# Attention on one core: the value products of two quads in one block

### Which function is being tuned?

```python
q = _gelu(jnp.concatenate([q_c, q_r], axis=-1)).reshape(b, s, H, HD).transpose(0, 2, 1, 3)
k = _gelu(jnp.concatenate([k_c, k_r], axis=-1)).reshape(b, s, H, HD).transpose(0, 2, 1, 3)
scale = 1.0 / math.sqrt(HD)
scores = jnp.einsum('bhqd,bhkd->bhqk', q, k) * scale
causal = jnp.triu(jnp.ones((s, s), dtype=bool), k=1)
scores = jnp.where(causal[None, None], -jnp.inf, scores)
attn = jax.nn.softmax(scores, axis=-1)
out = jnp.einsum('bhqk,bhkd->bhqd', attn, v)
```

### What was edited?

Before, the plan puts one `pv` event, that of quad n - 2, behind the scores of every quad n. Now it puts none behind the scores of an even quad, and those of quads n - 3 and n - 2, one behind the other, behind the scores of an odd quad. A pending `o_turn` comes behind the first of the two, and the last tile of a block is always the second of two. The weights by which the max events are spread follow: an even quad is weighted by its scores alone, and each value product has a constant of 225 in place of 350.

```diff
-LAG = 2
...
+    def returning(n):
+        return [q for q in ((n - 3, n - 2) if n % 2 else ()) if q >= 0 or carried]
+
     def weight(n):
-        back = 0.0 if n < LAG and not carried else 4 * width_of(n - LAG) * 0.46 + 350.0
+        back = sum(4 * width_of(q) * 0.46 + 225.0 for q in returning(n))
         ahead = 4 * width_of(n) / 2.4 if with_scores else 0.0
         return back + ahead
...
         order += turns
-        if n >= LAG or carried:
-            i, j = QUADS[(n - LAG) % NQ]
-            i -= NQB if n < LAG else 0
-            order.append(("pv", n - LAG))
+        for q in returning(n):
+            i, j = QUADS[q % NQ]
+            i -= NQB if q < 0 else 0
+            order.append(("pv", q))
             if turn_o is not None:
                 order.append(("o_turn", turn_o))
                 turn_o = None
```

### Where does the old version spend its time?

How to read it: one execution, slowest core, us unless ns; L and a number is a source line. 1 busy time by engine, 2 the same in 40 slices (tenths; PEclk the granted TensorE clock), 3 DMA queues, 4 the chain that set the end, 5 groups by cost and what they waited for, 6 DMA issues and landing times.

```text
span 1513.6 us, 24672 instructions
## 1 busy us (share of the span) xinstructions
PE 1246.1 (82%) x7952; PEld 661.6 (44%) x7952; DVE 1006.5 (67%) x2744; ACT 713.8 (47%) x1111; POOL 276.5 (18%) x352
## 2 busy tenths in 40 slices
PE   6556388855899999989989989999999998678265
PEld 5546234423444444434434434444434433458265
DVE  6635244545878977878878877877878770147354
ACT  2211265620156656656656656656656678122011
POOL 5734345540000000000000000000000000337444
PEclk9998688875579998999989989998989999985577
DMA  9354256786160080080070160160160000740453
GB/s 314 80 136 135 78 167 222 222 202 145 22 97 9 1 123 6 2 122 6 13 111 6 19 105 6 19 105 6 24 101 6 5 8 5 197 140 12 116 138 92
DMA packets 114300, 125.66 MB, mean 83 GB/s; under 512 B 50714, under 2 KB 85471, under 8 KB 109896
## 3 DMA queue, kind: packets, MB, share of 16 engines
q1 hardware_dynamic: 105320, 122.39, 35.6%
q0 software_dynamic: 8864, 1.81, 0.7%
HBM read 83.68 MB, written 69.25 MB: 101 GB/s over the span
## 4 chain that ended last, share of the span: by engine, by line
PE 43%; DMA 21%; issue 12%; DVE 12%; POOL 4%; ACT 3%; SPq 3%; POOLq 1%; DVEq 0%; ACTq 0%
PE psum L1122 14%; PE psum L1079 13%; DMA att_d<-ob 10%; PE psum L1101 6%; DVE pmax L1390 5%; DMA xs<-xr_d 3%; DVE unread_max L1392 2%; DMA att<-att_d 2%; POOL xr_d L744 2%; DMA ks<-k_d 2%; DMA x_d<-yt,xs 1%; DMA out_dram<-yt,xs 1%; PE psum L1108 1%; PE psum L964 1%; PE psum L1046 1%
## 5 line engine op out<-in xcount | busy, mean ns | idle before, releaser
L919 ACT ACTIVATE prob<-psum 128x1024 f32<-128x1024 f32 (+3 forms) x640 | 541.2, 896 | 312.1 <-PE psum L1101 191.6
L1390 DVE TENSOR_REDUCE pmax<-psum 128x1 f32<-128x512 f32 x768 | 488.5, 684 | 60.2 <-PE psum L1079 57.3
L1079 PE MATMUL psum<-ks,qs 48*128 48x512 f32 (+3 forms) x1280 | 471.6, 488 | 62.9 <-DMA ks<-k_d 25.0
L1079 PEld LDWEIGHTS psum<-ks,qs 48*128 48x128 f32 x1280 | 209.4, 200 | 385.2 <-DVE pmax L1390 191.4
L1101 PE MATMUL psum<-qs,ks 50*128 50x512 f32 (+3 forms) x1280 | 325.8, 414 | 10.5 <-ACT prob L919 9.8
L1122 PE MATMUL psum<-prob,vg 128*32 128x512 f32 (+3 forms) x2560 | 320.3, 575 | 0.0
L1392 DVE CUSTOM_DVE_ANT_0 unread_max<-psum,mask_q 128x128 bf16<-128x128 f32 (+3 forms) x512 | 231.0, 485 | 59.3 <-PE psum L1079 57.6
L1101 PEld LDWEIGHTS psum<-qs,ks 50*128 50x128 f32 x1280 | 171.4, 197 | 39.1 <-ACT prob L919 34.4
L806 POOL TENSOR_TENSOR mhl<-nmax,mhl 128x16 f32<-128x16 f32 x32 | 7.0, 220 | 902.9 <-DVE mhl L1402 902.9
L1007 PE MATMUL psum<-ident,xs 128*128 128x128 f32 x156 | 40.9, 354 | 90.2 <-DMA xs<-xr_d 88.7
L870 ACT CAST xnT<-psum 128x256 fp32r<-128x256 f32 x78 | 29.1, 373 | 172.4 <-PE psum L1007 172.4
(11 more groups left out here) (132 smaller groups left out, 1090.7 us busy)
## 6 DMA issues: line engine op xcount, KB each, us to landing
xs<-xr_d SPq DMA_DIRECT2D x78, 256.5 KB, 2.9
qs<-q_d SPq DMA_DIRECT2D x48, 256.0 KB, 9.1
ks<-k_d SPq DMA_DIRECT2D x48, 256.0 KB, 19.8
xt<-x_d SPq DMA_DIRECT2D x64, 128.0 KB, 3.4
v_d<-vt SPq DMA_DIRECT2D x32, 256.0 KB, 3.1
q_d<-part SPq DMA_DIRECT2D x32, 256.0 KB, 2.7
k_d<-part SPq DMA_DIRECT2D x32, 256.0 KB, 3.0
vg<-v_d SPq DMA_DIRECT2D x8, 1024.0 KB, 25.5
```

Source lines behind the costliest of these rows:

```text
L919: act.activation(prob[:, n % NPB, 2 * p:2 * p + 2, c0:BLK], psum[:, 2 * p:2 * p + 2, c0:BLK], ACT.Exp, scale=SCALE).then_inc(c_exp, 1)
L1079: pe.matmul(psum[:, shared_bank(slot), 0:width], qs[z][p0:p0 + ROWS, h // 2, q0:q0 + P], ks[z][p0:p0 + ROWS, h // 2, c * BLK:c * BLK + wid ...
L1390: dve.reduce_max(top, psum[:, shared_bank(slot), 0:width], AX_X).then_inc(c_mxread, 1)
```

### How fast was the old version?

| what | value |
|---|---|
| median of 3 runs | 1502.88 us (1500.98 to 1514.01) |
| profiled execution | 1515.32 us, span 1513.6 us |
| busy over the span | PE 82%, VectorE 67%, ScalarE 47%, GpSimd 18% |
| 560 to 1290 us (attention): busy of 730 us | PE 687.9, VectorE 560.3, ScalarE 460.7 |
| granted TensorE clock there | 0.94 |
| chain that ended last | PE 43%, DMA 21% (`att_d<-ob` alone 10%), issue 12%, VectorE 12% |

### Did it help?

The edit cost 13.1% of the run time.

The kernel after takes 1703.12 us (median; 1699.73 to 1709.89) against 1508.45 us of the kernel before: a ratio of 1.1315 with a 95% interval of 1.1236 to 1.1394. It is 195 us slower.

A forecast was written before the change was run, and what follows sets the result against it. TensorE and VectorE, coupled through three shared banks, were taken to bound the attention together. 5 us (fixed cost less last group) + 12 (store wait) + 6 (half-clock stretch) = 23 us faster: 1480 us, range 1452 to 1508.

The forecast's parts named there:

- a stretch at half clock: TensorE after each stall at a group's start: if the half-clock stretch goes too, up to 24 us; a quarter counted, 6 us.
- The fixed cost saved: TensorE's value products: about 0.15 us per block, 160 of 320 blocks vanish, at most 24 us; a third counted, 8 us.
- The wait for the older store: Start of each group: the division into a reused buffer waits less for an older store, about 2 of each 2.8 us; 12 us.
- That the order feeds the other engines as well as before: Attention: VectorE's queue of three banks (2.05 us) hardly covers two value products (1.85 us); no loss for this in the sum.
- the worst case: VectorE's waits for scores, 42.8 us, grow 0.2 us in each of 160 pairs: about 1535 us; slower by over 1%, chance 0.13.
- That the clock would stay or get better: TensorE's clock in the attention: no loss counted, only a possible gain at group starts, counted as 6 us.
- The last group: Two value products in a row delay the scores that ScalarE waits for in the last group: a loss of some 3 us.

### Why was the prediction wrong?

The prediction was 1480 us, 23 us faster: a fixed cost of TensorE saved in every second block, a wait for a store made shorter, perhaps a stretch at half clock that goes with this wait, less a small loss in the last group. That VectorE would be starved it put at nothing in this sum.

- **The fixed cost saved: right in mechanism.** Two value products of full width in one block took 1.86 us where two single ones took 2.00. But TensorE's saving was lost in waits and in a lower clock.
- **The wait for the older store: right.** It was to lose 12 of the 17.0 us that VectorE stood waiting for an `att_d` store before dividing into the reused buffer; all 17.0 are gone.
- **That the order feeds the other engines as well as before: the step that failed.** The prediction compared three shared banks, 2.05 us of reductions, with a block of 1.85 us. For the worst case it let VectorE's waits grow by 0.2 us in each of 160 pairs of quads, but the 0.2 us that these numbers give are time to spare, and no row is named for a growth of this size. It also counted only one of the two kinds of reduction that wait. Over the whole attention VectorE's waits for max matmuls grew from 91.1 to 269.7 us, 1.1 us for each pair. At full clock VectorE stood idle for 1.27 us around a block of 1.86 us, as it had two reductions of 0.55 us left and not three of 0.68, and ScalarE for 1.48. At half clock the same block lasted 3.57 us; VectorE stood idle for 3.74 us and ScalarE for 4.97. In the plan, behind the block comes a quad with one to three max events, and then one with four to eight, which three banks cannot take ahead, so that TensorE waits for VectorE and ScalarE. The three engines take turns where they used to overlap.
- **That the clock would stay or get better: wrong.** It was granted at 0.83 in the attention, after 0.94. In one block it was 0.50 with TensorE busy all the time, 0.91 in the next 4 us, in which TensorE waited between matmuls, and 0.57 in the 4 us behind that, with TensorE busy again. So it was low in the block, which is then longer and starves the others more. In the attention (560 to 1290 us) no idle time ahead of TensorE's matmuls was longer than 1.0 us; that one was a wait for ScalarE's exponentials. The Trainium skill, "TensorE: Matmul & The Clock Gate", section "HAM oscillation — how this bites in real kernels", describes a kernel whose bursts of matmuls alternate with waits for a DMA and start slow again each time. This trace agrees on the slow burst (0.50) but not on the waits, none of which is for a DMA there. Its section "A second HAM failure mode: psum-queue depth-cycling" tells of short idle times between groups of matmuls, as banks are cycled, that make the clock swing; that is nearer to the waits here, of 1.0 us at most.
- **The last group: mis-sized.** It has few max events, and the delayed scores were given 3 us. It grew from 87.8 to 112.9 us, by 25, while its clock fell from 0.96 to 0.80. With exponentials of half the length it took 91.8 us at 0.94, so what it lost hangs on the exponentials, at least in part.

The main cause of the 195 us is that two neighbouring quads now load the engines unevenly, so that VectorE, and less ScalarE, run dry during the block of value products and are waited for behind it, while TensorE's clock falls. Three measurements show it. With the reductions cut to a quarter, the kernel after fell from 1703 to 1506 us with a clock of 0.94, and what the change costs against the kernel before with the same cut was 81 us (1506 against 1425): some 114 us of the 195 hang on VectorE. With the max events spread as before and the block kept, the kernel took 1634 us, 8.3% above before: the block is enough without the new spread. With the new spread alone, and one value product behind each quad, it took 15.7% more than before (1740 us in its fastest run): an uneven order is enough without any block. That the 81 us that are left are ScalarE's is argued and not shown: with short reductions it idled 1.6 us at each of two blocks and needed 5.4 us for two quads, against 4.8 in the kernel before with the same cut, and some 27 of the 81 lie in the last group, where VectorE has little to reduce. With half-length exponentials the kernel after took 1630 us; the kernel before was not run with these.

What stays open is how much of the loss the clock makes by itself. By clock, the 134.7 us of a group after, at 0.84 on average, are 112.8 us of full-clock time, and the 111.6 us before, at 0.94, are 104.8: an estimate of 8 us more for waiting and 15 us more for the clock, if TensorE sets the pace throughout, which was not shown. TensorE's idle time in 640 us of the attention, 31.7 us before and 57.2 after, points the same way. Within one run, too, time went with the clock: in the kernel after with short reductions, groups of the same work took 105 us at 0.98 and 113 us at 0.88 in turn. Which of the two led is not known. An attempt to hold the clock with 508 added matmuls raised it from 0.83 to 0.89, but made the kernel 4% slower; the matmuls stood ahead of the scores.

### What carries over to other kernels?

Where several engines feed each other through a few buffers, count for each block of work how long the others can go on with what they have queued, and count it at both clock levels of TensorE: the block here lasted 1.86 us at full clock and 3.57 at half. Count with the buffers as the order really fills them, and not with all of them full. A saving in one engine's fixed cost (0.14 us per pair of quads here) is worth little against an order that makes engines take turns (about 1.2 us per pair: 23 us over 20 pairs of a group). When work is moved, spread the rest so that every step still holds a like share for each engine; and where the moved work itself is what is uneven, that is not enough: with an even spread of the max events the block still cost 8.3%.

### What did the runs show of the hardware?

TensorE's clock went from 0.50 to 0.91 and back to 0.57 in neighbouring rows of the trace, in step with the order of the work, though no idle time ahead of its matmuls was longer than 1.0 us from 560 to 1290 us; 508 matmuls added between its other work raised the mean from 0.83 to 0.89. The value products of two quads took 0.14 us less in one block than in two (1.86 against 2.00 us).
